# Taking the means of three layer norms out of the weights, squares summed by ScalarE's accumulator, and one C product moved between engines

### What is the reference?

```python
def _layernorm(x, axis=-1, eps=1e-05):
    m = jnp.mean(x, axis=axis, keepdims=True)
    v = jnp.var(x, axis=axis, keepdims=True)
    return (x - m) / jnp.sqrt(v + eps)

# attention part: D_MODEL 128, D_STATE 16, D_CONV 4, D_INNER 256, DT_RANK 64
xi, z = jnp.split(x @ W_in, 2, axis=-1)
xc = silu(causal_depthwise_conv(xi, conv_w) + conv_b)
dt_r, Bp, Cp = jnp.split(xc @ W_x, [DT_RANK, DT_RANK + D_STATE], axis=-1)
dt = softplus(dt_r @ W_dt + b_dt);  A = -exp(A_log)
h = exp(dt[..., None] * A) * h + dt[..., None] * B_i[:, None, :] * x_i[..., None]   # for each token
y = einsum('bds,bs->bd', h, C_i)
attn = ((y + xc * D) * silu(z)) @ W_out

# FFN part: 8 experts, top 2, INTER 176, shared expert 352
scores = softmax(x @ gate_w.T);  wdense = normalized top-2 weights
y = einsum('te,eth->th', wdense, einsum('eti,eih->eth', silu(x@wg) * (x@wu), wd))
ffn = y + (silu(x @ swg) * (x @ swu)) @ swd

x = x + _layernorm(attn(_layernorm(x)))
x = x + _layernorm(ffn(_layernorm(x)))
```

### Which lines change?

- The columns of `w_out`, `s_down` and `w_down` are centred once, on VectorE in the opening (`centre`), so that the attention output and the FFN output come out of TensorE with mean zero. The down weights are loaded earlier for it, and TensorE waits for the centring before it first uses them.
- The mean of x (A) is kept in `neg_mean` and serves for x1 too, as what is added to x has mean zero.
- For O, 2 and G the sum of squares is taken by ScalarE (`Square` with `accum_out`, four blocks each; for x1 with the negated mean as bias). GpSimd makes variance + eps from it, then the power.
- The scaling of O and G goes into VectorE's addition, now one scalar_tensor_tensor for each of four blocks; ScalarE's scaling of O and G is gone.
- Unit 23 leaves `POOL_UNITS`: eight C products per batch are on GpSimd in place of nine, one more on VectorE.
- The orders on all engines, and of the DMA queue, are new; `silu_z(0, ·)` comes ahead of batch 0's softplus.

```diff
-    POOL_UNITS = (1, 5, 9, 13, 17, 21, 23, 25, 29)
+    POOL_UNITS = (1, 5, 9, 13, 17, 21, 25, 29)
...
             def opening():
-                load_xres(0); load_x(1); store_bc(0); load_b(0, 0); load_c(0, 0); load_b(0, 1); load_c(0, 1)
-                load_b(0, 2); late_weights(); load_c(0, 2); load_b(0, 3); load_x(2); load_c(0, 3); store_bc(1)
...
+                load_xres(0); late_weights(); load_x(1); load_xres(1); store_bc(0); load_b(0, 0); load_c(0, 0)
+                load_b(0, 1); load_c(0, 1); load_c(0, 2); load_b(0, 2); load_b(0, 3); load_c(0, 3); load_x(2)
...
-            def scales(b, at, rs, nm, var_ready, pow_done, rs_ready):
-                pool.wait_ge(var_ready, b + 1)
-                G.tensor_tensor(rs[:, at], rs[:, at], neg_half[:, at], ALU.pow).then_inc(pow_done, 1)
-                pool.wait_ge(pow_done, b + 1)
-                G.tensor_tensor(nm[:, at], nm[:, at], rs[:, at], ALU.mult).then_inc(rs_ready, 1)
...
             def scales_o(i):
-                scales(i, blocks(i), rsO, nmO, varO_ready, powO_done, rsO_ready)
+                at = blocks(i)
+                pool.wait_ge(ssO_ready, i + 1)
+                if i:
+                    pool.wait_ge(x1_ready, i)
+                G.tensor_scalar(rsO[:, at], ssO[:, at], 1.0 / DM, EPS, ALU.mult, ALU.add).then_inc(varO_ready, 1)
+                pool.wait_ge(varO_ready, i + 1)
+                G.tensor_tensor(rsO[:, at], rsO[:, at], neg_half[:, at], ALU.pow).then_inc(rsO_ready, 1)
...
+                G.tensor_tensor(nm2[:, at], neg_mean[:, batch(i), at], rs2[:, at], ALU.mult).then_inc(rs2_ready, 1)
...
-            def normalize_o(i):
-                acte.wait_ge(rsO_ready, i + 1)
-                o = by_block(in_bank("o", i))
-                normalize(each_block(i), o, o, rsO, nmO, on_ready)
+            def sum_squares(blocks_of, of, squares, ss, done, mean=None):
+                for q in blocks_of:
+                    bias = {} if mean is None else dict(bias=mean[:, q:q + 1])
+                    last = A.activation(squares[:, q], of[:, q], ACT.Square, accum_out=ss[:, q:q + 1], **bias)
+                last.then_inc(done, 1)
+
+            def stats_o(i):
+                acte.wait_ge(o_ps, i + 1)
+                if i:
+                    acte.wait_ge(varO_ready, i)
+                sum_squares(each_block(i), by_block(in_bank("o", i)), sqO, ssO, ssO_ready)
+
+            def stats_x1(i):
+                acte.wait_ge(x1_ready, i + 1)
+                if i:
+                    acte.wait_ge(var2_ready, i)
+                sum_squares(each_block(i), x1[:, batch(i) % 2], sq2, ss2, ss2_ready, neg_mean[:, batch(i)])
...
+            def centre(w, sums, summed, count, done):
+                V.tensor_reduce(sums, w, AX.X, ALU.add).then_inc(summed, 1)
+                dve.wait_ge(summed, count)
+                V.scalar_tensor_tensor(w, sums.unsqueeze(2).broadcast_to(w.shape), -1.0 / DM, w, ALU.mult, ALU.add).then_inc(done, 1)
+
+            def centre_out():
+                dve.wait_ge(early_loaded, 16 * EARLY)
+                centre(w_out[:], w_sum[:, 0:NH], out_summed, 1, out_centred)
+
+            def centre_down():
+                dve.wait_ge(late_loaded, 16 * LATE)
+                tail = SHARED[NSH - 1]
+                centre(s_down[:, 0:NSH - 1], w_sum[:, NH:NH + NSH - 1], down_summed, 1, down_centred)
+                centre(s_down[0:tail, NSH - 1:NSH], w_sum[0:tail, NH + NSH - 1:NH + NSH], down_summed, 2, down_centred)
+                centre(w_down[:], w_sum[:, NH + NSH:NH + TILES], down_summed, 3, down_centred)
...
             def add_x(i):
-                b, at = batch(i), blocks(i)
-                dve.wait_ge(on_ready, i + 1)
+                b = batch(i)
+                o = by_block(in_bank("o", i))
+                dve.wait_ge(rsO_ready, i + 1)
                 dve.wait_ge(xres_loaded, 16 * (b + 1))
-                V.tensor_tensor(x1[:, b % 2, at], by_block(in_bank("o", i))[:, at], x1[:, b % 2, at], ALU.add).then_inc(x1_ready, 1)
+                for q in each_block(i):
+                    last = V.scalar_tensor_tensor(x1[:, b % 2, q], o[:, q], rsO[:, q:q + 1], x1[:, b % 2, q], ALU.mult, ALU.add)
+                last.then_inc(x1_ready, 1)
...
             def opening():
-                stats_x(0); weave_taps(); round_gate(); rest_of_gate(); round_up(); rest_of_up(); stats_x(1)
-                make_dt(0, 0); add_relu(0, 0); make_u(0, 0); skip_diagonals(); scan(0, 0); scan(0, 1)
...
+                stats_x(0); weave_taps(); round_gate(); rest_of_gate(); round_up(); centre_down()
+                rest_of_up(); make_dt(0, 0); add_relu(0, 0); make_u(0, 0); stats_x(1); centre_out()
+                skip_diagonals(); scan(0, 0); make_dt(0, 1); scan(0, 1); times_c(0, 0); scan(0, 2); scan(0, 3)
...
```

More of the change, by code:

```diff
@@ new lines, in opening @@
+                normalize_x(0); take_xnT(0); silu_conv(0, 0); silu_conv(0, 1); silu_z(0, 0); take_xproj(0)
+                silu_z(0, 1); take_dt(0, 0); softplus_log(0, 0); take_dt(0, 1); discount(0, 0)
+                softplus_log(0, 1); discount(0, 1); discount(0, 2); normalize_x(1); discount(0, 3)
+                discount(0, 4); take_xnT(1); discount(0, 5); discount(0, 6); discount(0, 7); discount(0, 8)
+                silu_conv(1, 0); discount(0, 9); discount(0, 10); discount(0, 11); discount(0, 12)
@@ new lines, in opening @@
+                silu_z(1, 1); take_yT(0, 1); discount(1, 3); discount(1, 4); discount(1, 5); stats_o(0)
+                discount(1, 6); normalize_x(2); discount(1, 7); discount(1, 8); take_xnT(2); stats_x1(0)
+                discount(1, 9); discount(1, 10); discount(1, 11); silu_conv(2, 0); discount(1, 12)
+                discount(1, 13); normalize_x1(0); discount(1, 14); discount(1, 15); discount(1, 16)
+                silu_conv(2, 1); discount(1, 17); discount(1, 18); take_x1T(0); take_xproj(2); discount(1, 19)
@@ new lines, in opening @@
+                discount(1, 20); discount(1, 21); router_exp(0); silu_tile(0, 0); silu_tile(0, 1)
+                take_w_feat(0); silu_tile(0, 2); discount(1, 22); take_dt(2, 0); discount(1, 23)
+                softplus_log(2, 0); discount(1, 24); silu_tile(0, 3); discount(1, 25); discount(1, 26)
+                discount(1, 27); discount(1, 28); silu_tile(0, 4); silu_z(2, 0); silu_tile(0, 5)
+                discount(1, 29); discount(1, 30); take_yT(1, 0); discount(1, 31); discount(2, 0)
+                take_dt(2, 1); softplus_log(2, 1); discount(2, 1); discount(2, 2); discount(2, 3)
@@ new lines, in opening @@
+                normalize_x1(1); silu_tile(0, 13); discount(2, 17); discount(2, 18); take_x1T(1)
+                take_xproj(3); discount(2, 19); discount(2, 20); discount(2, 21); load_exponentials()
+                router_exp(1); silu_tile(1, 0); stats_f(0); silu_tile(1, 1); take_w_feat(1); silu_tile(1, 2)
+                discount(2, 22); discount(2, 23); take_dt(3, 0); discount(2, 24); softplus_log(3, 0)
+                discount(2, 25); silu_tile(1, 3); discount(2, 26); discount(2, 27); discount(2, 28)
@@ L688, in iteration @@
+                silu_tile(1, 4); silu_z(3, 0); silu_tile(1, 5); discount(2, 29); discount(2, 30)
+                take_yT(2, 0); discount(2, 31); discount(3, 0); take_dt(3, 1); softplus_log(3, 1)
+                discount(3, 1); discount(3, 2); discount(3, 3); silu_tile(1, 6); silu_z(3, 1); silu_tile(1, 7)
+                take_yT(2, 1); silu_tile(1, 8); discount(3, 4); stats_o(2); discount(3, 5); discount(3, 6)
+                discount(3, 7); silu_tile(1, 9)
             def iteration(i):
@@ new lines, in closing @@
+                discount(7, 15); discount(7, 16); silu_tile(5, 12); normalize_x1(6); silu_tile(5, 13)
+                discount(7, 17); take_x1T(6); discount(7, 18); discount(7, 19); discount(7, 20); router_exp(6)
+                silu_tile(6, 0); stats_f(5); silu_tile(6, 1); discount(7, 21); discount(7, 22)
+                silu_tile(6, 2); take_w_feat(6); silu_tile(6, 3); discount(7, 23); discount(7, 24)
+                silu_tile(6, 4); discount(7, 25); discount(7, 26); discount(7, 27); discount(7, 28)
@@ new lines, in closing @@
+                silu_tile(6, 5); take_yT(7, 0); silu_tile(6, 6); silu_tile(6, 7); discount(7, 29)
+                discount(7, 30); discount(7, 31); silu_tile(6, 8); silu_tile(6, 9); take_yT(7, 1)
+                silu_tile(6, 10); stats_o(7); silu_tile(6, 11); silu_tile(6, 12); stats_x1(7)
+                silu_tile(6, 13); normalize_x1(7); take_x1T(7); take_yT(8, 1); silu_tile(7, 0); stats_f(6)
+                silu_tile(7, 1); stats_o(8); silu_tile(7, 2); router_exp(7); silu_tile(7, 3); silu_tile(7, 4)
@@ L785, in _ @@
             V = nc.vector
-            def stats(before, of, src, st, mv, rs, nm, step, ready):
-                at, n = range(NQ)[of], of.stop - of.start
-                for q in at:
-                    V.bn_stats(st[:, q], src[:, q]).then_inc(step, 1)
-                dve.wait_ge(step, before + n)
```

(112 more changed lines are left out.)

614 lines of the change are left out of this document (257 added, 357 removed).

### Where does the old version spend its time?

One profiled execution on the slowest core, in us unless ns is written; L12 is line 12 of the kernel. 1 busy time (PEld: TensorE's weight loads), 2 busy tenths in 40 slices (PEclk: granted clock), 3 DMA queues, 4 the chain that ended last, 5 costly groups with the idle time before them and its releaser, 6 DMA issues.

```text
span 651.4 us, 10772 instructions
## 1 busy us (share of the span) xinstructions
PE 577.1 (89%) x3570; PEld 464.1 (71%) x3570; DVE 603.5 (93%) x1121; ACT 527.2 (81%) x807; POOL 578.1 (89%) x408
## 2 busy tenths in 40 slices
PE   7559677989998999999998999999998987999996
PEld 5246563678676886777777776787777776788896
DVE  5999999999999999999999999999999999998543
ACT  2888676898998999898998989898898979785642
POOL 1399799899989999999999999999999999997444
PEclk9779697889998999999999999999999998999999
DMA  8680670363004710156005620166001930010000
GB/s 225 237 356 20 252 268 17 133 259 131 17 18 182 276 80 18 68 227 259 17 13 195 256 93 17 69 227 260 1 0 30 394 131 1 1 34 2 17 1 16
DMA packets 28439, 78.41 MB, mean 120 GB/s; under 512 B 4161, under 2 KB 19681, under 8 KB 20193
## 3 DMA queue, kind: packets, MB, share of 16 engines
q1 hardware_dynamic: 28384, 77.74, 32.4%
HBM read 75.11 MB, written 2.62 MB: 119 GB/s over the span
## 4 chain that ended last, share of the span: by engine, by line
POOL 29%; PE 19%; DVE 12%; issue 9%; ACT 2%; DMA 1%; SPq 0%; POOLq 0%; DVEq 0%; ACTq 0%
POOL hb L407 14%; POOL act L421 5%; DVE s_ps L880 5%; POOL hb L414 4%; PE f_ps L1293 3%; PE y_ps L1211 2%; PE misc_bank L1162 2%; DVE hb L887 2%; PE g_ps L1254 2%; PE u_ps L1254 2%; DVE hb L880 1%; POOL dt L392 1%; POOL u L396 1%; PE g_ps L1256 1%; PE u_ps L1256 1%
## 5 line engine op out<-in xcount | busy, mean ns | idle before, releaser
L407 POOL TENSOR_TENSOR hb<-u,b_all 128x1024 f32<-128x1024 f32 x128 | 303.4, 2377 | 11.6 <-PE y_ps L1211 8.3
L880 DVE TENSOR_TENSOR_SCAN s_ps<-s_ps,hb 128x512 f32<-128x512 f32 x184 | 222.1, 1218 | 3.2 <-ACT s_ps L590 3.2
L590 ACT ACTIVATE s_ps<-dt,a_neg 128x512 f32<-128x512 f32 x256 | 169.3, 685 | 29.1 <-DVE hb L887 20.5
L515 ACT ACT_TABLE_LOAD x115 | 147.5, 1283 | 2.7 <-PEq L1490 0.7
L1211 PE MATMUL y_ps<-ident,hb 128*128 128x128 f32 x1024 | 145.6, 279 | 2.7 <-POOL hb L414 2.0
L1211 PEld LDWEIGHTS y_ps<-ident,hb 128*128 128x128 f32 x1024 | 123.2, 145 | 26.4 <-issue 12.9
L421 POOL TENSOR_TENSOR act<-act,w_feat 128x512 f32<-128x512 f32 (+1 forms) x99 | 114.6, 1161 | 23.6 <-DVE act L959 20.9
L887 DVE TENSOR_TENSOR hb<-s_ps,c_all 128x512 f32<-128x512 f32 x184 | 122.3, 676 | 0.9
L643 ACT ACTIVATE silu_g<-g_ps 128x512 f32<-128x512 f32 (+3 forms) x126 | 69.4, 551 | 48.1 <-PE g_ps L1256 41.2
L959 DVE TENSOR_TENSOR act<-silu_g,u_ps 128x512 f32<-128x512 f32 (+3 forms) x126 | 77.7, 617 | 21.6 <-PE u_ps L1256 14.6
L414 POOL TENSOR_TENSOR hb<-hb,c_all 128x512 f32<-128x512 f32 x72 | 92.2, 1284 | 0.4 <-DVE hb L880 0.2
(11 more groups left out here) (173 smaller groups left out, 904.3 us busy)
## 6 DMA issues: line engine op xcount, KB each, us to landing
b_all<-bc_dram SPq DMA_DIRECT2D x32, 1024.0 KB, 6.7
c_all<-bc_dram SPq DMA_DIRECT2D x32, 1024.0 KB, 5.4
xln<-in_L_attn_x_dram SPq DMA_DIRECT2D x8, 256.0 KB, 3.1
x<-in_L_attn_x_dram SPq DMA_DIRECT2D x8, 256.0 KB, 6.6
out_dram<-y_out SPq DMA_DIRECT2D x7, 256.0 KB, 3.0
c_all<-in_L_ffn_wg_dram SPq DMA_DIRECT2D x1, 704.0 KB, 6.8
c_all<-in_L_ffn_wu_dram SPq DMA_DIRECT2D x1, 704.0 KB, 4.6
w_down<-in_L_ffn_wd_dram SPq DMA_DIRECT2D x1, 704.0 KB, 12.9
```

The source lines that it names most:

```text
L407: G.tensor_tensor(hb[:, n % SLOTS:n % SLOTS + 2], u[:, h].unsqueeze(1).broadcast_to([P, 2, L]), b_all[:, s:s + 2], ALU.mult).then_inc(bu_r ...
L515: A.preload_act_table_set(name)
L590: A.activation(s_ps[:, n % BANKS], dt[:, h], ACT.Exp, scale=a_neg[:, h, s:s + 1]).then_inc(dA_ready, 1)
L880: V.tensor_tensor_scan(h_of, s_ps[:, n % BANKS], hb[:, n % SLOTS], 0.0, ALU.mult, ALU.add).then_inc(scan_done, 1)
```

### How fast was the old version?

| what | value |
|---|---|
| median time (3 runs) | 652.56 us (652.07 to 652.63) |
| profiled execution | 653.38 us, its span 651.4 us |
| mean granted TensorE clock | 0.961 |
| VectorE busy | 603.5 us (93%) |
| GpSimd busy | 578.1 us (89%) |
| TensorE busy | 577.1 us (89%) |
| ScalarE busy | 527.2 us (81%) |
| busy from 40 to 115 us: GpSimd, VectorE, ScalarE | 69.52, 71.36, 55.59 us of 75 |
| busy from 115 to 190 us | 70.02, 73.85, 67.38 us of 75 |
| busy from 190 to 265 us | 72.48, 73.41, 68.25 us of 75 |
| busy from 600 to 652 us | 24.58, 24.42, 23.54 us of 52 |
| C product on VectorE (x184), on GpSimd (x72) | 676 ns, 1284 ns |
| VectorE scalar_tensor_tensor, 512 columns (in `make_dt`) | 688 ns |

### Did it help?

The kernel needs nearly the same time, 0.38% less.

The changed kernel takes 650.13 us (649.06 to 651.38, six runs), against 652.6 us before on the same chip: ratio 0.9962, 95% interval 0.9950 to 0.9974. It is faster, by 2.5 us in place of the 8.1 us forecast, and just outside the range at its upper end. The profiled execution has a span of 649.6 us (651.4 before).

What follows compares the result with a forecast made beforehand. GpSimd and VectorE together were taken to bound the kernel from the second to the seventh batch, GpSimd alone after the change; -8.6 -2 +3 -0.5 = -8.1 us gave 644.5 us, range 639.5 to 650.0 us.

Steps and rivals of the forecast that it cites:

- GpSimd has 1.1 us less work per batch: GpSimd, each batch: loses a 1.28 us C product and two 0.2 us multiplies, gains three 0.2 us operations; net -1.1 us.
- VectorE loses 3.7 us per batch, so it has slack: VectorE, each batch: 5 us of norm work goes, one C product and dearer additions come; net about -3.7 us, mostly slack.
- GpSimd alone becomes the limit: Batches after the change: GpSimd, relieved by 1.1 us, alone sets the pace, and most of VectorE's relief ends as slack.
- GpSimd gives 8.6 us over eight batches: All eight batches: GpSimd's lighter work shortens the kernel by about 8.6 us.
- ScalarE gets 2 to 3 us more per batch and has room for it: ScalarE, each batch: twelve squares for eight scalings add 2 to 3 us, held by its 8 us of idle time.
- a bad outcome: ScalarE at about 69 of 72 us holds up scans and tiles; with the late start 655 us; slower given 0.08.
- The opening pays 3 us for the centring: Before the first scan: centring puts about 5 us on VectorE, slack earns part back, 3 us charged.
- 2 us come back where GpSimd idled between 40 and 265 us: Between 40 and 265 us, where VectorE was fuller and GpSimd idled some us: 2 us gained.
- The end is 0.5 us shorter: End of the kernel: the last norm is shorter by some 0.5 us.

### Why was the prediction wrong in size: the relief came, and falls of TensorE's clock took most of it back?

**Main cause.** The changed kernel is 2.5 us faster and not 8.1 us, and the largest single reason that the runs show, 3.5 us, is that TensorE's clock falls in its new order. The change takes about 1.6 us off each steady batch (72.7 to 71.1 us), and this is lost again in the two batches in which the clock falls, batches 4 and 5 of the profiled execution (72.5 and 72.7 us). The new order has a gap of 1.96 us in front of the second z product, where TensorE waits for VectorE's dt; the kernel before had 0.60 us there. Behind that gap the granted clock was at 0.50, its 1.2 GHz level, for 3.4 us, and the delay went on over ScalarE and VectorE to GpSimd. With eight useless transposes in the gap the kernel took 646.43 us, ratio 0.9909 (0.9895 to 0.9924), against 650.13 us, ratio 0.9962 (0.9950 to 0.9974), without them. With a useful tile of work moved into the gap it took 646.57 us, which is the same. So of the 5.9 us that the change gives with the gap filled, 3.5 us were lost to the clock.

That leaves about 2 us of the 5.6 us that are missing. They are the sum of larger misses in both directions, as the end of each batch in the profiles shows (us, change against the kernel before):

| stretch | forecast | changed kernel | with the gap filled |
|---|---|---|---|
| batch 0, with the opening | +1.9 | +2.0 | -0.6 |
| batches 1 to 3 | -5.2 | +0.6 | +0.8 |
| batches 4 to 7 | -4.3 | -3.8 | -6.5 |
| the end | -0.5 | -0.6 | -0.6 |
| sum | -8.1 | -1.8 | -6.9 |

The forecast's 8.6 us from GpSimd are spread here evenly over eight batches. Batches 1 to 3 gave nothing, where 5.2 us were forecast; batches 4 to 7 would have given 1.6 us each in place of 1.1. That the kernel with the gap filled ends only 1.9 us above the forecast 644.5 us is in part luck, as these two misses cancel. The 2.6 us between the two kernels in batch 0 arose before their orders differ, so they are the spread between executions.

The Trainium skill, "TensorE: Matmul & The Clock Gate", Part 1, "What's actually happening", says of this gate that the default state is throttled and that activity releases it. This case's trace agrees in part: filled gaps kept the clock at 1.00, and TensorE had been busy 0.75 of 2.8 us when it was found at half. But with 0.66 of 2.7 us before the same gap one batch later the clock stayed up, and that batch took 71.1 us.

Behind the first two of four such gaps the clock fell, behind the last two it did not. The profiles of the kernel with nine of twelve squares left out and of the one without the centring, which have the same four gaps, show it at the same two. What decides it stays open. Only one execution of each kernel was profiled, so how often the others lost the clock is not known.

Point by point:

- *GpSimd has 1.1 us less work per batch.* Right. In a batch of 72.7 us it was busy 71.8 us before, in one of 71.1 us with the gap filled 70.7 us; over the kernel it lost 8.4 us, where 8.6 us were forecast.
- *VectorE loses 3.7 us per batch, so it has slack.* The direction was right, the size too large: 72.05 us busy per batch before, 69.70 us with the gap filled, so 2.4 us. An addition in four pieces is 0.4 us dearer than in one, where 0.3 was forecast. Part of the rest is that the busy times of small groups overlap at their edges, so that their sum of 1.7 us per norm was more than a norm's work takes from first start to last end (1.55 us in the opening of the kernel before); what remains is not taken apart here.
- *GpSimd alone becomes the limit.* This is the step that failed. Where the clock stays up the trace fits it: the batch is then 71.1 us with GpSimd busy 70.7. That GpSimd's own work sets that length is argued from its busy time and not shown, as giving it a ninth product put a wait of 4.6 us into TensorE's order and took 668.95 us. In the kernel as it is the step does not hold: GpSimd idled 1.3 and 1.6 us in one wait in each of the two batches in which the clock fell, and had no such wait in the batch in which it did not. The prediction had set TensorE aside, since it had 4 us of each 75 to spare, and put nothing on its clock. But TensorE's idle time is not harmless when it stands in one piece: it brought the slow clock to the products behind it, and these were on the path to GpSimd. The term that it put at nothing measured 3.5 us.
- *GpSimd gives 8.6 us over eight batches.* Wrong for the first four. The prediction had called the two engines the limit only from the second batch on, yet it counted the relief in all eight. In the kernel before GpSimd was busy 63.3 of 67.4 us in batch 1 and 70.8 of 74.7 us in batch 2, so its work did not fill them. In batch 3 that work did not shrink: 69.8 us before, 70.4 us after.
- *ScalarE gets 2 to 3 us more per batch and has room for it.* It has, and the size was too large: 65.0 us busy per batch before and 65.2 us with the gap filled. Four squares with their accumulator reads take 1.1 us from first start to last end, since a read runs beside the next square, while the four scalings they replace take 1.5 us. With nine of the twelve squares left out the batch still took 72.7 us, so ScalarE, which the forecast named as the cause of a bad outcome, was not it.
- *The opening pays 3 us for the centring.* Probably too much. The centring is some 6 us of work on VectorE, and VectorE waits up to 1.4 us more for the down weights. But with it left out VectorE waits 3.5 us there for ScalarE's softplus, and the first scan comes at 31.7 us instead of 32.9 to 34.5 us. Leaving the centring out made the changed kernel 1.6 us faster and the kernel with the gap filled 0.6 us, by medians whose intervals are 1 us to either side.
- *2 us come back where GpSimd idled between 40 and 265 us.* They did not. With the gap filled the third batch's scan ends at 232.2 us and the fourth's at 303.8 us, against 232.6 and 303.6 us before; all the gain of that kernel, 6.9 us of span, comes from the fifth batch on. Batch 1 grew from 67.3 to 69.4 us and batch 2 shrank from 74.7 to 72.7 us. Part of this is the clock again: behind another wait of TensorE, of 1.46 us in batch 2, it fell in five of the six profiles that have the changed kernel's order there, and in the sixth, with the gap filled and the centring left out, it stayed up and batch 2 took 71.2 us. What lengthened batch 1 was not tried and stays open.
- *The end is 0.5 us shorter.* Right, as far as one profile says: from the product with the gate that closes the last batch's scan to the end of the span 59.0 us before, 58.5 us after.

### What carries over to other kernels?

When two engines bind a loop and both are relieved, look at every engine's longest single wait in the new order, not at its share of idle time: one TensorE gap of 2 us, on an engine that is 95% busy, gave back all that the removed work had taken off that batch (72.7 us, as before, against 71.1 with the gap filled). If TensorE must wait, put useful work or even filler into the wait, and compare the length of the products behind it with the same ones elsewhere (2.04 against 1.13 us here). Setup work in front of a loop costs less than its length where the engine would have waited there anyway: here 6 us of it moved the first scan by 1.2 to 2.8 us. And look at a saving batch by batch: here all of it came from the fifth batch on, where the forecast had spread it over eight.

### What did the runs show of the hardware?

- The clock fell behind two of four gaps of 1.96 us with the same instructions around them, and behind the same two of the four in three profiled kernels. In the profile before, waits of 0.60 and 1.1 us in the steady batches left it at 1.00, and behind one of 2.54 us (at 208 us) eight matmuls took 2.05 us in place of 1.13.
- Behind a wait of 1.46 us in batch 2 the clock was once kept (1.00 from 218 to 224.5 us, with the gap filled and the centring left out) and once lost at the same place (0.74 in the same stretch, with the gap filled). With nine products on GpSimd a wait of 2.05 us there left it at 1.00 too. So no length of a gap that tells the two apart can be read from these traces.
- A square with an accumulator output is two instructions on ScalarE: 266 to 276 ns for 128 columns from PSUM and some 200 ns to read the accumulator. They overlap with their neighbours, so four blocks took 1.1 us (387.32 to 388.43 us in the kernel after), less than the 1.5 us of four scalings with scale and bias.
